# Four lanes of one kernel: new rounds in the second part, and lanes a quarter of a sequence apart

**Profiler page.** How to read it: one execution, slowest core, us unless ns; L and a number is a source line. 1 busy time by engine, 2 the same in 40 slices (tenths; PEclk the granted TensorE clock), 3 DMA queues, 4 the chain that set the end, 5 groups by cost and what they waited for, 6 DMA issues and landing times.

```text
span 3506.0 us, 58694 instructions
## 1 busy us (share of the span) xinstructions
PE 2876.1 (82%) x21827; PEld 2249.4 (64%) x21827; DVE 2199.3 (63%) x7008; ACT 1789.0 (51%) x4471; POOL 1317.6 (38%) x1400
## 2 busy tenths in 40 slices
PE   4779999999999999956878957788768778587886
PEld 2358888888888888844656545575446565365654
DVE  4346666666666666646656775567766567755676
ACT  4644544544454445434555645655546556356564
POOL 2434433433343343428261044721182520547110
PEclk9579999999999999977988868998879898798997
DMA  1000000000000000020000000000000000000000
GB/s 28 1 1 1 2 1 1 1 2 1 1 1 2 1 1 1 1 69 1 1 1 1 1 13 1 1 1 1 7 7 1 1 1 1 12 1 1 1 1 7
DMA packets 18909, 15.83 MB, mean 5 GB/s; under 512 B 2880, under 2 KB 17344, under 8 KB 18624
## 3 DMA queue, kind: packets, MB, share of 16 engines
q1 hardware_dynamic: 18624, 12.07, 1.2%
HBM read 9.97 MB, written 2.10 MB: 3 GB/s over the span
## 4 chain that ended last, share of the span: by engine, by line
PE 23%; POOL 11%; DVE 10%; ACT 9%; DMA 1%; issue 1%; SPq 0%; POOLq 0%; DVEq 0%
ACT work L910 4%; PE psum L1162 3%; POOL work L996 3%; PE psum L857 3%; POOL work L1000 3%; DVE work L784 3%; ACT work L1196 2%; PE psum L1154 2%; PE psum L1170 2%; POOL work L989 2%; POOL work L990 2%; PE psum L859 1%; PE psum L812 1%; PE psum L1043 1%; PE psum L848 1%
## 5 line engine op out<-in xcount | busy, mean ns | idle before, releaser
L626 POOL TENSOR_TENSOR a_turn<-a_turn,a_raw 128x544 f32<-128x544 f32 (+1 forms) x384 | 441.8, 1161 | 806.1 <-DVE a_raw L559 806.0
L410 PE MATMUL psum<-a_state 128*128 128x136 f32 x3072 | 414.3, 287 | 0.5 <-DVE a_state L565 0.5
L415 PE MATMUL psum<-a_raw 128*128 128x136 f32 x3072 | 406.1, 283 | 5.8 <-DVE a_raw L559 5.8
L410 PEld LDWEIGHTS psum<-a_state 128*128 128x128 f32 x3072 | 381.9, 194 | 29.8 <-issue 28.8
L415 PEld LDWEIGHTS psum<-a_raw 128*128 128x128 f32 x3072 | 374.3, 191 | 39.4 <-issue 28.2
L498 ACT ACTIVATE a_turn<-a_state 128x544 f32<-128x544 f32 (+1 forms) x320 | 182.0, 580 | 353.2 <-DVE a_state L565 351.7
L559 DVE SCALAR_TENSOR_TENSOR a_raw<-a_state,psum 128x544 f32<-128x544 f32 x384 | 275.1, 719 | 113.9 <-PE psum L410 109.8
L728 POOL TENSOR_TENSOR small<-small,minus_half 128x2 f32<-128x2 f32 x144 | 99.7, 694 | 641.7 <-DVE small L722 640.8
L565 DVE SCALAR_TENSOR_TENSOR a_state<-psum,a_turn 128x544 f32<-128x544 f32 x320 | 229.9, 722 | 115.9 <-PE psum L415 68.2
L1196 ACT ACTIVATE work<-work,small 128x128 f32<-128x128 f32 (+1 forms) x512 | 190.7, 445 | 174.4 <-DVE small L1227 174.4
L910 ACT ACTIVATE work<-work,small 128x128 f32<-128x128 f32 (+1 forms) x512 | 218.2, 510 | 106.2 <-DVE small L958 106.2
(11 more groups left out here) (244 smaller groups left out, 6712.3 us busy)
## 6 DMA issues: line engine op xcount, KB each, us to landing
stream<-in_x SPq DMA_DIRECT2D x4, 512.0 KB, 6.2
x<-in_x SPq DMA_DIRECT2D x16, 128.0 KB, 2.2
out<-x SPq DMA_DIRECT2D x16, 128.0 KB, 1.8
b_wqkv<-in_b_wqkv SPq DMA_DIRECT2D x2, 768.0 KB, 5.4
f_w<-in_f_w SPq DMA_DIRECT2D x2, 341.0 KB, 6.1
b_rope<-in_b_rope SPq DMA_DIRECT2D x2, 256.0 KB, 4.3
b_wo<-in_b_wo SPq DMA_DIRECT2D x2, 256.0 KB, 5.9
d_w<-in_d_w SPq DMA_DIRECT2D x2, 256.0 KB, 2.8
```

The source lines that it names most:

```text
L410: mm = pe.matmul(out_of(j), st[:, j, 0:P], st[:, j, :], start=True, stop=True)
L415: mm = pe.matmul(out_of(j), diff[:, j, 0:P], diff[:, j, :], start=True, stop=True)
L626: pool.tensor_tensor(lin[:, :, columns], part[:, :, columns], diff[:, :, columns], ALU.subtract).then_inc(*did("pool.lin"))
```

**Old kernel.**

| what | before |
|---|---|
| time, median of 3 runs (lowest to highest) | 3531.87 us (3522.68 to 3539.55) |
| the profiled execution's own time; its span | 3507.38 us; 3506.0 us |
| TensorE busy in the span | 2876.1 us (82%) |
| VectorE busy | 2199.3 us (63%) |
| ScalarE busy | 1789.0 us (51%) |
| GpSimd busy | 1317.6 us (38%) |

**Task.**

```
...
x = x + _layernorm(_L0_ffn_ref(_layernorm(x), ...))   # two layers: window attention (8 heads of 64) and a gated GELU block
x = x + _layernorm(_L1_attn_ref(_layernorm(x), ...))  # causal attention, 16 heads of 8, with a bias by distance
x = x + _layernorm(_L1_ffn_ref(_layernorm(x), ...))   # 8 experts of rank 64, the best two mixed
...
# in the window attention
q = l2norm(q) * qs
k = l2norm(k) * ksc
q, k = rotary_xpos(q, k)
o = local_attention(q, k, v)
x = x + o @ wo
...
```

**Modification.** A sequence now takes 126 rounds. The exponentials of both attentions and of the experts get a round of their own, one after the round of the peaks. In the window attention q, k and v are projected one after the other, q and k each keep their own rows (`x_q`, `x_k`), the squares are read from the copies in SBUF and written to `k_turn`'s memory, and the transposes of q and k come after all three projections. The reciprocal root of a norm becomes a logarithm and an exponential on ScalarE, and the addition to `x` goes from VectorE to GpSimd. Lane n starts 31 n rounds after lane 0.

```diff
-            dve.tensor_scalar(var, mv[:, :, 1], LN_EPS, None, ALU.add).then_inc(*did("dve.var"))
-        def pool_rstd(lane):
...
-            pool.tensor_tensor(rs, var, minus_half[:, 0:TPS], ALU.pow).then_inc(*did("pool.rstd"))
+        def act_rstd(lane):
...
+            act.wait_ge(*at("dve.aggr"))
+            act.activation(rs, mv[:, :, 1], ACT.Ln, bias=eps[:, 0:1]).then_inc(*did("act.var_log"))
+            act.wait_ge(*at("act.var_log"))
+            act.activation(rs, rs, ACT.Exp, scale=-0.5).then_inc(*did("act.rstd"))
...
-            dve.tensor_tensor(x, x, here, ALU.add).then_inc(*did("dve.x"))
+        def pool_residual(lane, x, here, again):
+            did, at = seq.of(lane)
+            yield
+            pool.wait_ge(*at("dve.scaled"))
+            pool.tensor_tensor(x, x, here, ALU.add).then_inc(*did("pool.x"))
+            yield
...
 def pe_local
+            projected(0, "q")
+            yield
+            projected(1, "k")
+            yield
+            yield
+            projected(2, "v")
+            yield
             yield
             pe.wait_ge(*at("act.v"))
             pe.wait_ge(*at("dve.v"))
+            turned(x_q, "q")
+            yield
+            yield
+            pe.wait_ge(*at("act.q_turned"))
+            pe.wait_ge(*at("dve.q_turned"))
+            turned(x_k, "k")
+            yield
...
                             mm.then_inc(*did(f"pe.scored{h}"))
                 yield
+                yield
                 for h in range(2):
                     pe.wait_ge(*at(f"act.exped{h}"))
...
 def pool_local
+            sined(x_q, 0, "q")
+            yield
+            cosed(x_q, 0, "q")
+            yield
+            added(x_q, "roped_q")
+            yield
+            sined(x_k, 1, "k")
+            yield
+            cosed(x_k, 1, "k")
+            yield
+            added(x_k, "sum")
+            yield
...
-        interleave([(pe_sequences(n), dve_sequences(n), act_sequences(n), pool_sequences(n)) for n in range(min(LANES, n_seq))], 3)
+        interleave([(pe_sequences(n), dve_sequences(n), act_sequences(n), pool_sequences(n)) for n in range(min(LANES, n_seq))], 31)
```

**Outcome.** The kernel now needs 3.3% more time.

The kernel became slower: 3649.57 us (median of 4 runs, 3638.55 to 3656.59) against 3532.49 us before, a ratio of 1.033 with a 95% interval of 1.029 to 1.037.

The account below looks back on a forecast made before the run. The prediction took lanes in step asking for the same engine at once as the limit, with no engine full over 500 us. Ramp 475, full sets 1320 and loading 60 make 1855, about 160 less: 3375 us, range 3285 to 3485.

Parts of the forecast that it names:

- thin start and end: Second part: rounds with only one to three lanes at work, 186 of 597, forecast to cost 475 us.
- full set of 405 us: Second part: one sequence on each of four lanes, estimated at 405 us with queues in program order, for 490 before.
- 3.26 full sets: Second part: the 411 rounds with all four lanes at work, forecast at 1320 us.
- the sum: Second part: 475 us of ramp, 1320 of full sets and 60 of loading make 1855, about 160 less.
- a steadier clock: Full sets: TensorE's work, 377 us at a granted clock of 0.85, would be nearer 345.
- queues in program order: Full sets: the condition under which a set was estimated at 405 us, with TensorE's work nearer 345.
- The price of the ramp: Second part, start and end with one to three lanes: forecast to cost 475 us.
- Six thin quarters: Start and end of the second part: 290, 310 and 350 us per set going up and again going down, 475 us.
- three quarters at 290, 310 and 350 us a set: One end of the second part: its share of the six ramp quarters that together were to cost 475 us.
- The sum's own 60 us of loading: Second part: about 60 us of loading, counted beside the ramp's 475 and the full sets' 1320.
- mixing: Lanes a quarter apart: GpSimd's additions (1272 ns each) and ScalarE's exponentials (445 ns) run under another lane's products.
- The slower side: Second part: thin ramp drops the clock and costs 620 us, full sets take 430 or more; 3580 us, chance 0.08.

**Why the prediction was wrong.**

The prediction was 3375 us: 160 us gained, as full sets that shrink from 490 to 405 us pay for a thin start and end. The kernel took 3650 us.

1. **The main cause: the thin end costs 199 us and the full sets gain nothing.** A set is one sequence on each of the four lanes. With lanes a quarter of a sequence apart, 236 us pass after lane 0's last store, for 37 us before; the four lanes finish one after another, and in this stretch TensorE is busy 159 of 236 us at a clock of 0.67. The thin start gives back only 62 us, and three full sets of 477 us became 481 us. These three make up the whole difference of 149 us between the two traces. With the lanes three rounds apart again, and every other part of the change left in, the kernel took 3402 us, 3.7% less than before; with the old rounds and only the offset, 3701 us, 5.1% more. The offset alone turned a gain into a loss.

2. **The step that failed is the full set of 405 us.** It took 481; over the 3.26 full sets of the sum that is 248 us. The sum needed two things: that TensorE's work in a set would shrink from 377 to 345 us at a steadier clock, and that its waits would fall from 113 to 60 us. Neither came. TensorE was busy 367 to 380 us a set, 375 on average, at a granted clock of 0.83 to 0.86, for 366 us at 0.86 to 0.87 before, and its waits were 106 us for 109. The 60 us of waits had no row behind them. The prediction named the queues in program order, but as a small allowance: each engine runs its instructions in that order, so a matmul that waits for one lane holds the ready matmuls of the other three behind it.

3. **The price of the ramp was forecast too low by a smaller amount.** Six thin quarters were to cost 475 us. From the first load on the kernel took 2103 us, which less 3.26 sets of 481 us leaves 535. With the 248 us of the sets, these 60 us are the whole miss from there on, 308 us. The thin end was forecast rightly: three quarters at 290, 310 and 350 us a set make 237 us, for 236 measured. The start was not: 21 us of loading fall into it, and TensorE had a clock of 0.50 to 0.57 in its first 100 us. The sum's own 60 us of loading lie ahead of the first load, where the trace shows TensorE at the first part until 1548 us.

4. **One late producer was probably most of what the offset added to a set.** TensorE waited 34 us a set for GpSimd before, 24 of them ahead of the transposes of q and k. The new rounds with the lanes in step left 8 to 11 us, all for the rotated k; the offset made that 27 us, up to 11 us at once. With three empty rounds ahead of the transposes of k in both window attentions, and 33 rounds between lanes for 31, no wait of TensorE for GpSimd was left in a full set, a set fell from 481 to 457 us, close to the 454 us of the lanes in step, and the kernel to 3574 us, 1.014 of before where the change alone took 1.033. That is 24 of the 76 us by which the set missed its 405 us; nearly all the rest was there with the lanes in step too. The end of 235 us remained, and with it a time above that of before. As the empty rounds also change which stages of two lanes meet, the late k is the likely cause of these 24 us and not the proven one.

5. **The clock went the other way.** The forecast saw idle stretches with a low clock before and took mixing for a cure. Before, all lanes in step gave TensorE long dense stages at 1.00 and thin ones at 0.64 to 0.86, as in these 25 us of either kind:

```profile
2050.00:2075.00 25.00, 13.62 (x53) 10.51 (x54) 18.57 (x58) 8.90 (x16) 10.05 (x11) 0.64 0.06 16
2325.00:2350.00 25.00, 23.00 (x191) 20.09 (x190) 15.71 (x71) 15.41 (x36) 2.86 (x4) 1.00 0.01 1
```

   A quarter apart, short waits also fall between dense stages: after waits of 1.2, 0.3 and 0.2 us within 3 us the clock stood at 0.50, the lower of its two levels (1.2 GHz), for 12 us in which TensorE was full. The 2417 matmuls of a set took 375 us on average, for 351 with the same rounds in step, where a set was 454 us: of the 27 us between the two sets 25 are busy time and 2 are waits. The Trainium skill, "TensorE: Matmul & The Clock Gate", Part 1, says that the half rate is the default and activity lifts it; the trace agrees on the two levels, but there a TensorE that was busy throughout did not get the upper one for 12 us. Matmuls added in the waits raised the clock to 0.89 and cut the kernel's own matmul time from 379 to 329 us a set, but cost 100 us of TensorE themselves: 505 us a set, 3710 us in all. With the same filling the offset still cost 23 us a set over lanes in step. So that the longer sets are slower matmuls is shown, and whether a higher clock alone would shorten them isn't settled.

6. **What was right:** GpSimd left the path, from 11% to 5% of the span on the chain that ended last. The new rounds in step turned that into a set of 454 us for 477, with no offset needed; which of their parts (the rounds for the exponentials, q, k and v in a row, the norms on ScalarE) did most wasn't tried.

7. **The slower side** named in the prediction, a thin ramp of 620 us with sets of 430, had the right outcome by the wrong share: the ramp took 535 us, and the sets were worse than even that case.

**What to carry to other kernels.**

An offset between lanes is paid at every start and end: with four sequences per lane and a quarter of a sequence between the lanes, about 200 us at the end came against 62 us at the start. It pays only if the full sets together shrink by more than that. The idle shares of all engines don't tell whether they will: here TensorE's waits were 106 us a set with the offset for 109 before. With queues in program order, a wait is filled only where every producer is done before its consumer's place in the queue comes up. So look first for the one wait with the longest single stretch and move its consumer later; three empty rounds in each window attention were worth 24 us a set here, as much as all the new rounds in step.

**What the runs showed of the hardware.**

- TensorE can be fully busy at half its clock for 12 us on end, after waits of little over a microsecond (the kernel after, 2536 to 2548 us of its trace: 2.00 of every 2 us busy at a clock of 0.50). Its busy share says little by itself: 78% of a set with 379 us busy, and 77% with 366.
- A tiny VectorE operation on SBUF can stand for long while GpSimd works without a gap. In the kernel with the new rounds in step, the timeline (start us, us) shows the scaling of 16 numbers by 128 partitions busy for 13.00 us, and the next one like it, once GpSimd is done, for 0.16 us:

```profile
2551.11 13.00 DVE L992 TENSOR_SCALAR small<-small 128x16 f32<-128x16 f32 x1
...
2554.27 4.93 POOL L1053 TENSOR_TENSOR work<-work,b_rope 128x512 f32<-128x512 f32 x4
2559.17 4.92 POOL L1058 TENSOR_TENSOR work<-work 128x512 f32<-128x512 f32 x4
2564.03 0.16 DVE L993 TENSOR_SCALAR small<-small 128x16 f32<-128x16 f32 x1
```

  The Trainium skill, "SBUF — State Buffer", section "SBUF: two separate sides", says that GpSimd and a VectorE operation that works in a two-port mode, or reads two SBUF inputs, share a port pair under an exclusive lock, which the first to start holds for its whole instruction. The trace agrees as to the blocking, though it doesn't show the mode, but 13 us is ten times GpSimd's operations there (4.93 us for four): the waiting engine was passed over until GpSimd's row of operations ended. In that kernel the 32 operations of this line took 131 us together, the middle one 0.58 us, and 4% of the span on the chain that ended last; in the kernel with the lanes apart they took 17 us.
